# Second experts: bias rows loaded once and picked by a register on VectorE, instead of one bias transfer per tile

## The diff under test

`b12` becomes one row of 8 x 256. It is loaded once, copied to all partitions (8 KB in each), into the space of `X`, after the last store of X to `out` has landed and before the second tile's weights. VectorE adds the slice of the tile's expert: for the first 8 tiles at a fixed offset, for the other 31 at an offset that it reads from `eidi` into a register ahead of its wait for the matmuls. The two buffers `FB`, the transfer for each tile, and its two waits are gone.

```diff
-        FB = [Z0[:, 3584 + 256 * i:3840 + 256 * i] for i in range(2)]
+
+        B2 = X.rearrange("p c d -> p (c d)")[:, 0:E * D]
...
-        d_bias = [sem(f"d_bias{i}") for i in range(2)]
+        d_bias = sem("d_bias")
...
                 def out_row(i):
                     y = PB[6 + i % 2][:, 0:D]
+                    if l == 1:
+                        if i == 0:
+                            e.wait_ge(d_bias, 16)
+                        if i == E:
+                            e.wait_ge(v_eid[l], 1)
+                        if i < E:
+                            bias = B2[:, i * D:i * D + D]
+                        else:
+                            expert = e.value_load(eidi[0:1, i:i + 1], min_val=0, max_val=E - 1)
+                            bias = B2[:, bass.ds(expert * D, D)]
                     e.wait_ge(t_down[l], 2 * i + 2)
                     if i >= 2:
                         e.wait_ge(d_y[l][i % 2], landed(i - 2, 2))
...
-                        e.wait_ge(d_bias[i % 2], landed(i, 2))
-                        vc.step(e, e.tensor_tensor(FY[i % 2], y, FB[i % 2], ALU.add))
+                        vc.step(e, e.tensor_tensor(FY[i % 2], y, bias, ALU.add))
...
                     e.dma_start(WS[i % 2][:, 4096:6144], w_down[row(i, P), :]).then_inc(d_down[l][i % 2], 16)
-                    if l == 1:
-                        if i >= 2:
-                            e.wait_ge(v_y[l], i - 1)
-                        e.dma_start(FB[i % 2], b12[row(i, 1), :].partition_broadcast(P)).then_inc(d_bias[i % 2], 16)
...
                     stored(12, NC)
                     finished(3)
+                    e.wait_ge(d_res, 64)
+                    e.dma_start(B2, b12.partition_broadcast(P)).then_inc(d_bias, 16)
                     e.wait_ge(t_tab[1], 1)
                     e.wait_ge(d_xl[1][0], 16)
...
-        "b12": arr(L1_ffn_b2, E, D),
+        "b12": arr(L1_ffn_b2, 1, E * D),
```

## What the kernel has to compute

```python
logits = silu(x @ rw1 + rb1) @ rw2 + rb2
k_logits, k_index = top_k(logits, 2)
k_prob = softmax(k_logits)
for e in range(8):
    we = sum(where(k_index == e, k_prob, 0.0))
    h = silu(x @ w1[e] + b1[e]) @ w2[e] + b2[e]      # b2[e]: one row of 256
    out = out + we[:, None] * h
```

## The kernel as it stood

| | before |
|---|---|
| time, median of 3 runs | 1360.92 us (1360.55 to 1364.99) |
| profiled execution, its own time | 1368.55 us |
| profiled execution, span | 1366.8 us |
| TensorE matmul busy | 1180.5 us, 86% |
| VectorE busy | 520.4 us, 38% |
| ScalarE busy | 465.5 us, 34% |
| GpSimd busy | 479.6 us, 35% |
| traffic | 197.18 MB, mean 144 GB/s |

### One profiled run, no edit

The page is one execution under the profiler, slowest core; times in us unless marked ns, Lnnn a source line. Parts: engine busy times, 40 slices in busy tenths (PEclk is TensorE's granted clock), DMA queues, the critical chain, the costliest instruction groups (busy, mean ns, idle before and its releaser), DMA issues.

```text
span 1366.8 us, 19293 instructions
## 1 busy us (share of the span) xinstructions
PE 1180.5 (86%) x7110; PEld 863.4 (63%) x7110; DVE 520.4 (38%) x1256; ACT 465.5 (34%) x1067; POOL 479.6 (35%) x496
## 2 busy tenths in 40 slices
PE   2466799999995889999999999999948999998986
PEld 2246699999993444545445454434438888888875
DVE  1574322221114796767667676522060010000100
ACT  2111122221110245555555555663302333333331
POOL 0150111111113156767557675580002333333322
PEclk9885699999996689999999999999957999999998
DMA  6114487878862000000000000012005999999984
GB/s 202 50 62 154 170 292 277 292 291 305 325 251 100 0 1 1 1 17 1 1 1 17 1 1 16 9 39 101 0 0 196 317 306 315 294 308 302 330 299 124
DMA packets 53978, 197.18 MB, mean 144 GB/s; under 512 B 8539, under 2 KB 34397, under 8 KB 38013
## 3 DMA queue, kind: packets, MB, share of 16 engines
q1 hardware_dynamic: 39584, 173.35, 35.7%
q0 software_dynamic: 10464, 18.36, 5.5%
q10 hardware_dynamic: 3836, 4.24, 1.0%
HBM read 179.54 MB, written 16.38 MB: 143 GB/s over the span
## 4 chain that ended last, share of the span: by engine, by line
PE 66%; DMA 14%; DVE 10%; issue 4%; ACT 3%; POOL 1%; SPq 1%; ACTq 0%; POOLq 0%; DVEq 0%
PE PQ L394 16%; DMA out<-Z,SI 10%; PE PB L408 10%; PE PB L499 7%; PE PQ L484 7%; PE PB L468 5%; PE PQ L538 4%; PE PB L279 4%; PE PB L489 4%; DVE Z L872 3%; PE PQ L468 2%; DMA Z<-xn,SI 2%; PE PB L359 2%; DVE SM L585 1%; PE PQ L279 1%
## 5 line engine op out<-in xcount | busy, mean ns | idle before, releaser
L394 PE MATMUL PQ<-Z,WS 128*128 128x128 f32 x2720 | 329.4, 278 | 13.7 <-issue 12.6
L394 PEld LDWEIGHTS PQ<-Z,WS 128*128 128x128 f32 x2720 | 324.6, 194 | 26.1 <-issue 19.6
L408 PE MATMUL PB<-WS,Z 128*128 128x256 f32 x992 | 237.1, 383 | 0.0
L872 DVE TENSOR_REDUCE Z<-PB 128x1 f32<-128x402 f32 x340 | 183.4, 567 | 87.1 <-PE PB L468 85.8
L408 PEld LDWEIGHTS PB<-WS,Z 128*128 128x128 f32 x992 | 180.6, 192 | 19.9
L484 PE MATMUL PQ<-QS,KS 128*128 128x512 f32 x416 | 173.1, 437 | 7.3 <-ACT Z L1082 4.5
L1020 ACT ACTIVATE Z<-PQ,WS 128x128 f32<-128x128 f32 x312 | 88.9, 368 | 208.7 <-PE PQ L394 208.7
L468 PE MATMUL PB<-KS,QS 128*128 128x402 f32 x340 | 132.6, 402 | 15.6 <-DVE Z L872 6.8
L484 PEld LDWEIGHTS PQ<-QS,KS 128*128 128x128 f32 x416 | 77.1, 190 | 105.0 <-issue 60.8
L1082 ACT ACTIVATE Z<-PQ 128x512 f32<-128x512 f32 x208 | 109.7, 604 | 86.2 <-PE PQ L484 86.0
L1082 ACT ACTIVATE WS<-PQ 128x512 f32<-128x512 f32 x208 | 109.3, 605 | 80.6 <-PE PQ L484 80.6
(11 more groups left out here) (242 smaller groups left out, 1213.1 us busy)
## 6 DMA issues: line engine op xcount, KB each, us to landing
WS<-in_w SPq DMA_DIRECT2D x62, 1024.0 KB, 6.7
WS<-in_w SPq DMA_DIRECT2D x23, 2048.0 KB, 7.9
WS<-in_w SPq DMA_DIRECT2D x39, 1028.0 KB, 7.5
Z<-in_b SPq DMA_DIRECT2D x39, 128.0 KB, 6.7
xn<-WS SPq DMA_DIRECT2D x32, 128.0 KB, 1.7
X<-in_x SPq DMA_DIRECT2D x4, 512.0 KB, 10.7
WS<-yd SPq DMA_DIRECT2D x4, 512.0 KB, 5.5
out<-X SPq DMA_DIRECT2D x4, 512.0 KB, 2.9
```

The source lines that it names most:

```text
L394: t = e.matmul(bank[:, j * P:j * P + P], w[:, k, o:o + P], FXT[i % 2][:, k * P:k * P + P], start=k == 0, stop=k == 1)
L408: t = e.matmul(y, FS[c % 4][:, j * P:j * P + P], w[:, 4 * n + j, :], start=n == 0 and j == 0, stop=n == 1 and j == 3)
L872: e.tensor_reduce(MP[j % 2][:, i:i + 1], PB[bank_of["pc", r]][:, 0:PIECE], AX.X, ALU.max).then_inc(v_pc, 1)
```

## Timing with the edit

Change in run time: -0.47%.

| | before | after |
|---|---|---|
| median | 1364.89 us (8 runs, 1360.55 to 1367.23) | 1357.45 us (8 runs, 1353.53 to 1362.75) |
| ratio to before, 95% interval | 1 | 0.9953, 0.9933 to 0.9973 |
| profiled execution, its own time | 1368.55 us | 1362.75 us |
| traffic | 197.18 MB | 193.12 MB |

The change makes the kernel 0.47% faster, 6.4 us by the ratio: the way that was forecast, at about a third of the forecast size. The profiled execution after, at 1362.75 us, is the slowest of its eight.

The account below looks back on a forecast made before the run. The prediction took nearly saturated transfers, stretching the second experts' tiles, as the bound until TensorE limits. Removing bias transfers saves 14 to 25 us, say 18, additions costing nothing: 1343 us, 1333 to 1355 in 8 of 10 cases.

Parts of the forecast that it names:

- The price of the bias transfers: Second experts: 37 bias transfers, 4.85 MB, go; 14 us at the weights' queue's price, 25 us at the gathers' and scatters'.
- The upper figure: Second experts: 25 us (7.8%) for the bias transfers, at the price of the gathers and scatters, in rows of 1 KB.
- With the transfers nearly saturated, most of it comes off the scatters and the weights' landing, until TensorE is the limit: Second experts: most of the 14 to 25 us leaves the scatter chain and weights' landing; TensorE alone needs 282 us.
- the 18 us taken off for it: Second experts: the gain chosen within 14 to 25 us, since tiles already at TensorE's pace win nothing.
- That the scatters wait for each other and land faster with less traffic: Second experts: each scatter waits for the one before, 24 times for 138.5 us; 5 to 9 us among weights, 3.8 at the end.
- The one load of 1 MB costs nothing: Before the second experts: the added load lies where SyncE waits 97.5 us, so it costs nothing.
- The register loads on VectorE are hidden: Second experts: 31 register loads run while VectorE idles before its wait for the matmuls; if not hidden, they cost 23 us.
- VectorE's wait for the bias was given no term of its own: Second experts: the forecast's sum listed no gain from VectorE no longer waiting for bias transfers.
- SyncE's wait for VectorE goes, but the next load waits for later work anyway: Second experts: 13.8 us of SyncE's waits in 36 pieces go, but the next load waits for later work anyway.

Follow-up runs that it names:

- the early load: Kernel after, with the first matrix loaded without its eight bias columns and without waiting for ScalarE's last silu (experts' first bias left out): 1340.32 us, ratio to before 0.9822.

## Review

### Why the prediction was wrong: the price was right, but a second limit lay just behind the first

The main cause: the bias transfers did cost about as much as was forecast, but taking them away won only what lay between two limits of nearly the same length. With them, the scatters, each of which waits for the one before it, set the pace in about half of the stage or more: from 1036 us on their landing makes up 43% of the chain of waits in the kernel before and 79% with the traffic put back, against 34% after. Without them, the slots, the two buffers that hold the weights of the tiles in turn, stand in the way: the first matrix's part is refilled only after ScalarE's last silu has read its bias columns. With those columns left out and the load issued about 1.2 us earlier, the kernel after went from 1357.5 to 1340.3 us; with them left out and the load as late as before, it took 1355.3 us. The two factors tried apart and together, medians in us:

| | slot freed by ScalarE (as before) | slot freed by TensorE, about 1.2 us earlier |
|---|---|---|
| a bias transfer for each tile | 1363.0 | 1360.4 |
| none | 1357.5 | 1340.3 |

Either alone gives little: the bias transfers 5.5 us in this table (6.4 us by the ratio of the change itself), the early slot 2.6 us, which the intervals don't tell from nothing. Both together give 22.7 us.

That the scatters are the first limit is read from the traces, not shown by a run. No run cuts their chain while the bias transfers are there, so whether the chain or the transfers' own rate (311 to 316 GB/s in the three kernels with them, 318 at the most in any) sets it stays open.

- *The price of the bias transfers, 14 to 25 us of the engines' time.* Right. The packet records show 23.1 us in the stage before, and with the slots freed early the same traffic costs 20.0 us of the kernel's time (10 to 20 thousandths by the intervals, 14 to 27 us). The upper figure took the gathers and scatters alike as moving in pieces of 1 KB; the records show that only the scatters do, and the gathers move in packets of 4 KB.
- *With the transfers nearly saturated, most of it comes off the scatters and the weights' landing, until TensorE is the limit.* This step failed: of the 18 us taken off for it, 6.4 us came. The transfers' share of 0.95 looked like a limit, but when 5% of the bytes went, the rate fell from 311 to 300 GB/s, the weights' packets grew from 352 to 371 ns, and the load of the first matrix ended 7.0 instead of 7.2 us after its issue (medians). Part of this is the one execution: with every tile adding a row at a fixed place, no bias transfers and the same weights' loads, it was 308 GB/s, 364 ns and 6.5 us. Where TensorE runs at its pace it wants the load 6.99 us after the issue, before the change as after it, and 10 of 38 loads still ended later (13 before). So TensorE went on pausing there: 13.8 us in 14 pieces, 12.6 us before. The trace before held this: pauses that the profile calls "issue" ahead of the first matrix, among the costliest groups, and SyncE's waits for ScalarE ahead of each load, 64.8 us, which the change lengthened to 94.6 us. The prediction subtracted the price from the stage and asked only whether TensorE stood in the way, not whether the slots did.
- *That the scatters wait for each other and land faster with less traffic.* Right in direction, with a size that single traces don't settle: the median landing went from 6.6 to 6.3 us, was 7.0 us with the traffic put back, and 6.7 us with a row at a fixed place. But when every other tile was scattered elsewhere, so that a scatter could overlap the next, the kernel after gained only 4.6 us, to 1352.8 us, with 10.3 us of pauses ahead of the first matrix left.
- *The one load of 1 MB costs nothing.* Right: it was issued at 942.6 us and landed in 4.5 us, while SyncE waited for 94.4 us.
- *The register loads on VectorE are hidden.* Mostly. They run ahead of the wait, but the add with a computed address starts 0.146 us after the matmuls instead of 0.038 us. With every tile adding a row at a fixed place, and no register, the kernel took 1354.5 us, 2.9 us less, within the intervals; up to 3.3 us can lie there, and this stays open.
- *VectorE's wait for the bias was given no term of its own.* Right: with the traffic put back, and the add still from the rows loaded once, the time was 1363.0 us, that of before within its interval (0.9972 to 1.0013).
- *SyncE's wait for VectorE goes, but the next load waits for later work anyway.* Right, and a sign of the second limit: the 13.8 us went, and SyncE's waits for ScalarE grew by 30 us.

The range of 1333 to 1355 us took the freed time as won. A small part of the miss is the base: it was counted from the 1360.92 us of three runs, and eight runs of the kernel before gave 1364.89 us. A forecast that had put the 6.99 us that a load has beside the 7.2 us that it takes, both in the trace of the kernel before, would have seen a second limit close behind the first.

One thing stays open: single executions split the loss differently between the scatters, the gathers and the first matrix. With the first matrix loaded without its bias columns, but as late as before, the trace shows 5.5 us of pauses ahead of it where the kernel after shows 13.8, at nearly the same median; with a row at a fixed place it shows 4.7 us, and 11.3 us of TensorE's waits for gathered rows, which the early load cut to 5.6 us as well. So the wait table of one trace is no budget. The runs show that the two causes bind together, not how much each holds in one execution.

### What to carry to other kernels

A transfer taken out of a busy stage is worth its price only down to the next limit: before subtracting it, write down for each buffer how long its refill may take (from the issue to the first read) beside how long it takes. Where the two are equal, free the buffer earlier too, here by leaving the small bias columns out of the weights' slot; that and the removal of the bias transfers were worth 2.6 and 5.5 us alone and 22.7 us together. (The early load here left the first bias out; a kernel that keeps it would load it elsewhere, which no run tried.) A high DMA share doesn't say that the transfers are full: look whether the rate rises when the loads are issued earlier. At 0.93 it rose to 318 GB/s from 300 (308 and 309 in two other runs without bias transfers); with the bias transfers in place, at 0.97, only from 314 to 316.

Another part of the slot's time was overlooked, and no run tried it: SyncE reads the tile's expert into a register only after its wait for ScalarE. The loads of the first tiles, which need no register, had 7.72 us until TensorE wanted them at its pace, the later ones 6.99 us.

### What was not expected of the hardware

- A packet's recorded time seems to hold waiting. The median of the weights' packets stayed at 311 ns, but their mean went from 352 to 371 ns when the bias packets left (358 ns with them put back, 364 ns with a row at a fixed place and without them), and the busy share hardly fell (0.95 to 0.93). With the early load it was 364 ns without the bias packets and 333 ns with them. So engine time summed over packets can't be taken off one kind and credited to the rest.
- A VectorE add whose operand's address comes from a register started 0.108 us later after the wait for the matmuls than one with a fixed address; its own time was the same, 424 ns.
